# Query rows swapped and shifted by VectorE's shuffles instead of TensorE's products

**Profiler page.** How to read it: one execution, slowest core, us unless ns; L and a number is a source line. 1 busy time by engine, 2 the same in 40 slices (tenths; PEclk the granted TensorE clock), 3 DMA queues, 4 the chain that set the end, 5 groups by cost and what they waited for, 6 DMA issues and landing times.

```text
span 149.3 us, 3066 instructions; the slowest of 8 cores (148.2 to 149.3 us)
## 1 busy us (share of the span) xinstructions
PE 144.4 (97%) x1134; PEld 139.5 (93%) x1134; DVE 101.9 (68%) x361; ACT 97.0 (65%) x181; POOL 8.4 (6%) x32
## 2 busy tenths in 40 slices
PE   7899999999999999999999899999999999999993
PEld 7788969999999999999999799999999999999992
DVE  0868799999666769732487899993878954443541
ACT  3259999999987766400436999103386788777750
POOL 1372000070000000000000000000000000000000
PEclk9999999999999999999999999999999999999999
DMA  4999960000000000000000000000000000000001
GB/s 108 210 275 305 341 247 7 0 0 4 0 0 0 7 0 0 0 0 4 0 0 4 0 0 2 0 4 0 0 0 4 0 30 12 0 0 2 4 0 35
DMA packets 2463, 6.00 MB, mean 40 GB/s; under 512 B 400, under 2 KB 1296, under 8 KB 2448
## 3 DMA queue, kind: packets, MB, share of 16 engines
q1 hardware_dynamic: 2016, 5.52, 12.4%
q10 hardware_dynamic: 432, 0.29, 0.7%
HBM read 5.54 MB, written 0.26 MB: 39 GB/s over the span
## 4 chain that ended last, share of the span: by engine, by line
PE 85%; ACT 7%; DVE 5%; issue 1%; POOL 0%; DVEq 0%; POOLq 0%
PE banks L408 39%; PE banks L365 7%; PE banks L367 7%; PE banks L366 7%; PE banks L361 5%; PE banks L754 4%; PE banks L719 4%; PE banks L972 3%; ACT r L374 2%; PE banks L699 2%; ACT r L379 2%; ACT up_hi L337 1%; PE banks L620 1%; PE banks L471 1%; DVE best_in L507 1%
## 5 line engine op out<-in xcount | busy, mean ns | idle before, releaser
L408 PE MATMUL banks<-down_raw,r 128*128 128x128 f32 x544 | 71.4, 276 | 0.2 <-DVE r L393 0.2
L408 PEld LDWEIGHTS banks<-down_raw,r 128*128 128x128 f32 x544 | 66.4, 191 | 1.6 <-DVE r L393 0.6
L374 ACT ACTIVATE r<-banks 128x512 f32<-128x512 f32 x68 | 40.8, 601 | 28.4 <-PE banks L367 26.7
L393 DVE TENSOR_TENSOR r<-r,root 128x512 f32<-128x512 f32 x64 | 43.1, 689 | 21.5 <-ACT r L379 21.2
L379 ACT ACTIVATE r<-r 128x512 f32<-128x512 f32 x68 | 42.6, 633 | 1.4
L365 PE MATMUL banks<-xT_hi,up_hi 128*128 128x256 f32 x102 | 32.5, 318 | 0.0
L367 PE MATMUL banks<-xT_hi,up_lo 128*128 128x256 f32 x102 | 28.5, 280 | 0.0
L366 PE MATMUL banks<-xT_lo,up_hi 128*128 128x256 f32 x102 | 28.5, 280 | 0.0
L365 PEld LDWEIGHTS banks<-xT_hi,up_hi 128*128 128x128 f32 x102 | 19.4, 190 | 0.0
L366 PEld LDWEIGHTS banks<-xT_lo,up_hi 128*128 128x128 f32 x102 | 19.4, 190 | 0.0
L367 PEld LDWEIGHTS banks<-xT_hi,up_lo 128*128 128x128 f32 x102 | 19.2, 188 | 0.0
(11 more groups left out here) (136 smaller groups left out, 124.6 us busy)
## 6 DMA issues: line engine op xcount, KB each, us to landing
up_raw<-up_w SPq DMA_DIRECT2D x2, 640.0 KB, 10.4
down_raw<-down_w SPq DMA_DIRECT2D x2, 640.0 KB, 13.5
attn_b<-attn_in SPq DMA_DIRECT2D x1, 649.0 KB, 14.9
up_raw<-up_w SPq DMA_DIRECT2D x1, 512.0 KB, 8.1
down_raw<-down_w SPq DMA_DIRECT2D x1, 512.0 KB, 11.8
up_raw<-up_w SPq DMA_DIRECT2D x1, 256.0 KB, 6.8
down_raw<-down_w SPq DMA_DIRECT2D x1, 256.0 KB, 11.5
out<-x SPq DMA_DIRECT2D x2, 128.0 KB, 2.0
```

What stands on the lines that cost most here:

```text
L374: nc.scalar.activation(r[:, n % NR], H[n % NH], ACT.Relu).then_inc(S["relu"], 1)
L393: nc.vector.tensor_tensor(r[:, n % NR], r[:, n % NR], weights, ALU.mult).then_inc(S["weighted"], 1)
L408: i = nc.tensor.matmul(ACC[:, s], r[:, n % NR, k, s * P:(s + 1) * P], down_raw[:, c], start=c == 0 and s == 0, stop=c == NC - 1 and s == B ...
```

**Starting point.**

| what | value |
|---|---|
| time, median of 3 runs | 151.25 us (151.23 to 151.34) |
| profiled execution, its own time | 151.1 us |
| its span (slowest core) | 149.3 us |
| PE busy | 144.4 us, 97% |
| DVE busy | 101.9 us, 68% |
| ACT busy | 97.0 us, 65% |
| POOL busy | 8.4 us, 6% |
| share of PE in the chain that ended last | 85% (ACT 7%, DVE 5%) |
| granted TensorE clock of this core | 1.000 |

**Reference program.**

```python
# layer norm (ln_w, ln_b) of x gives h; q = h @ w_q; k, v = split(h @ w_kv); 16 heads of 8 channels
q, k = rope(q, theta), rope(k, theta)          # pairs (2i, 2i+1) are turned by an angle of the position
qk = einsum('bhkd,bhqd->bhkq', q, k) * HD ** (-0.5)
t = 1.0 + qk + 0.5 * qk * qk                   # Taylor softmax
attn = t / sum(t, axis=-1)
wv = einsum('bhkq,bhqd->bhkd', attn, v)
out = merge_heads(wv) @ w_o
# and ahead of and behind it, a feed-forward of experts:
# x = x + 0.5*ffn(ln(x)); x = x + attention(ln(x)); x = x + 0.5*ffn(ln(x))
# ffn: sigmoid router, 4 of 8 groups, 8 of 64 experts; every expert is computed:
#   sum_e c_e * (relu(x @ up_e)**2 @ down_e) + relu(x @ shared_up)**2 @ shared_down
```

**Patch.**

- The query is multiplied with `w_q` once; both products with the tables of angles read it, and a `stream_shuffle` swaps the neighbouring rows of the second one. The sign moves out of the table.
- The four shifted copies of the query are made by four `stream_shuffle` of 128x256 into `later_q`, and one product of 128x1024 makes the features; TensorE's shift products go away.
- At distance 4 half of the rows are free. ScalarE sets that half to 1 (`act_a_constant`), GpSimd sets the same half of the key feature once to 1 and 0 (`pool_features`), and so the state product carries the column sums; the products with ones, their copy and the addition in the normalisation go away.
- The key features are made by four instructions with the factor 1/8 in them, in place of one.
- The orders of all engines (the two lists and the three tables) are changed throughout.

```diff
 PE_SIDE = {
-    0: "xT:0 router:0", 1: "shared:0", 8: "xT:1", 10: "router:1", 11: "ccT:0", 28: "tables:0", 29: "ccT:1",
-    50: "hT:0", 52: "kv:0 q:0", 56: "shift:0 state:0.0", 57: "state:0.1 sums:0", 58: "outp:0", 61: "atT:0",
-    62: "y:0", 67: "xT:2", 68: "router:2", 75: "hT:1", 77: "q:1 kv:1", 78: "ccT:2", 79: "shift:1", 80: "state:1.0",
-    81: "state:1.1", 82: "sums:1 outp:1", 85: "atT:1", 86: "y:1", 92: "xT:3", 94: "router:3", 105: "ccT:3",
+    0: "xT:0 router:0", 1: "shared:0", 11: "xT:1", 13: "ccT:0", 20: "router:1", 31: "tables:0", 38: "ccT:1",
+    45: "hT:0", 47: "kv:0 q:0", 52: "state:0.0 state:0.1", 54: "outp:0", 56: "atT:0", 57: "y:0", 64: "xT:2",
+    65: "router:2", 77: "hT:1", 78: "ccT:2 q:1 kv:1", 88: "state:1.0 state:1.1", 90: "outp:1", 92: "atT:1",
+    93: "y:1", 98: "xT:3", 100: "router:3", 111: "ccT:3",
 }
 ACT_SIDE = {
-    0: "xT:0 sig:0", 1: "shared:0", 3: "high:0", 5: "high:1", 13: "xT:1", 15: "high:2", 16: "root:0", 17: "high:3",
-    18: "high:4", 19: "sig:1", 26: "sines:0", 33: "tables:0", 34: "root:1", 58: "hT:0", 60: "v:0 keys:0",
-    62: "sq:0", 64: "sums:0", 66: "atT:0", 68: "xT:2 sig:2", 78: "hT:1", 83: "v:1", 84: "root:2 sq:1", 85: "keys:1",
-    88: "sums:1", 90: "atT:1", 95: "xT:3", 97: "sig:3", 108: "root:3",
+    0: "xT:0 sig:0", 1: "shared:0", 3: "high:0", 21: "root:0", 29: "xT:1",
+    30: "high:1 sig:1 high:2 high:3 sines:0 high:4", 35: "tables:0", 42: "root:1", 49: "hT:0",
+    52: "v:0 keys:0 sq:0 constant:0", 56: "atT:0", 67: "xT:2", 68: "sig:2", 80: "hT:1", 81: "root:2", 83: "v:1",
+    84: "sq:1", 87: "keys:1", 92: "constant:1", 98: "atT:1 xT:3", 100: "sig:3", 116: "root:3",
 }
...
+    26: "kf:0 q:0 qf:0.0 qf:0.1 state:0.0 state:0.1", 28: "at:0 x2:0 norm:2", 29: "scale:2.0", 30: "scale:2.1",
+    33: "split:2",
...
+    36: "k:1", 37: "qf:1.0", 38: "qf:1.1", 39: "kf:1", 42: "state:1.0", 43: "state:1.1",
...
-        Q = SIDE[1].rearrange("p (w t) -> p w t", w=2)
-        QS = [Q, SIDE[0].rearrange("p (w t) -> p w t", w=2)]
+        Q = SIDE[1][:, 0:T]
         K = SIDE[2][:, 0:BS * D].rearrange("p (s d) -> p s d", s=BS)
         V = SIDE[3][:, 0:BS * D].rearrange("p (s d) -> p s d", s=BS)
         ST = [SIDE[2 + k][:, 0:NF // 2 * (D + 1)].rearrange("p (f w) -> p f w", w=D + 1) for k in range(2)]
-        SUMS = SIDE[0][:, 0:VW]
         OUT = SIDE[1][:, 0:BS * VW].rearrange("p (s w) -> p s w", s=BS)
...
         def pe_a_q(pe, u):
             pe.wait_ge(A["hT"], u + 1)
             pe.wait_ge(S["sig"], u + 2)
-            for w in range(2):
-                i = nc.tensor.matmul(Q[:, w], wq[:, w], hT[:, u], start=True, stop=True)
+            i = nc.tensor.matmul(Q, wq, hT[:, u], start=True, stop=True)
             i.then_inc(A["qp"], 1)
 
...
-            ve.tensor_tensor(q_parts[:], Q, tab_q[:], ALU.mult).then_inc(A["q_read"], 1)
+            ve.tensor_tensor(q_parts[:], bc(Q, 1, [P, 2, T]), tab_q[:], ALU.mult).then_inc(A["q_read"], 1)
             dve.wait_ge(A["q_read"], u + 1)
+            own.done(ve.stream_shuffle(q_parts[:, 1], q_parts[:, 1], [p ^ 1 for p in range(32)]))
             ve.tensor_tensor(qr[:, u], q_parts[:, 0], q_parts[:, 1], ALU.add).then_inc(A["qrot"], 1)
 
...
             products = kf[:, 1:ND].rearrange("p f s (h e) -> p f (s h) e", e=HD)
-            nc.vector.tensor_tensor(products, bc(keys, 1, [P, ND - 1, BS * HEADS, HD]), later, ALU.mult)\
-                .then_inc(A["kf"], 1)
+            dve.wait_ge(A["kf_set"], 1)
+            nc.vector.scalar_tensor_tensor(out=products[:, ND - 2, :, 0:HD // 2], in0=keys[:, :, 0:HD // 2], scalar=1.0 / HD,
+                                           in1=later[:, ND - 2, :, 0:HD // 2], op0=ALU.mult, op1=ALU.mult)
+            for d in range(ND - 2):
+                i = nc.vector.scalar_tensor_tensor(out=products[:, d], in0=keys, scalar=1.0 / HD,
+                                                   in1=later[:, d], op0=ALU.mult, op1=ALU.mult)
+            i.then_inc(A["kf"], 1)
 
...
-        def pe_a_shift(pe, u):
-
-            pe.wait_ge(A["qrot"], u + 1)
-            if u:
-                pe.wait_ge(S["root"], CB + 1)
-            for d in range(1, ND):
-                i = nc.tensor.matmul(QS[(d - 1) // 2][:, (d - 1) % 2], shift[:, d - 1], qr[:, u], start=True, stop=True)
-            i.then_inc(A["shifted"], 1)
-
         def dve_a_query_features(dve, u, k):
-            dve.wait_ge(A["shifted"], u + 1)
-            if u and k == 0:
-                dve.wait_ge(A["outp"], u)
-            nc.vector.tensor_tensor(qf[:, 1 + 2 * k:3 + 2 * k], QS[k], bc(qr[:, u], 1, [P, 2, T]), ALU.mult)\
-                .then_inc(A["qf_a" if k == 0 else "qf_b"], 1)
+
+            ve = nc.vector
+            if k == 0:
+                dve.wait_ge(A["qrot"], u + 1)
+                if u:
+                    dve.wait_ge(A["qf_a"], u)
+                for d in range(1, ND):
+                    i = ve.stream_shuffle(later_q[:, d - 1], qr[:, u], [p // HD * HD + (p + d) % HD for p in range(32)])
+                i.then_inc(A["shuffled"], 1)
+            else:
+                dve.wait_ge(A["shuffled"], u + 1)
+                if u:
+                    dve.wait_ge(A["outp"], u)
+                ve.tensor_tensor(qf[:, 1:ND], later_q[:], bc(qr[:, u], 1, [P, ND - 1, T]), ALU.mult)\
+                    .then_inc(A["qf_a"], 1)
+
+        def act_a_constant(act, u):
+            act.wait_ge(A["qf_a"], u + 1)
+            nc.scalar.activation(qf[:, ND - 1], qf[:, ND - 1], ACT.Identity, bias=free_half, scale=used_half)\
+                .then_inc(A["qf_b"], 1)
 
...
-        def pe_a_sums(pe, u):
-            pe.wait_ge(A["v"], u + 1)
-            pe.wait_ge(A["qf_b"], u + 1)
-            for s in range(BS):
-                i = nc.tensor.matmul(SUMS, ones[:], va[:, u, s], start=(s == 0), stop=(s == BS - 1))
-            i.then_inc(A["sums_p"], 1)
-
-        def act_a_sums(act, u):
-            act.wait_ge(A["sums_p"], u + 1)
-            nc.scalar.activation(sums[:, u], SUMS, ACT.Copy).then_inc(A["sums"], 1)
 
...
-            dve.wait_ge(A["sums"], u + 1)
-            ve.tensor_tensor(total[:], OUT, bc(sums[:, u], 1, [P, BS, VW]), ALU.add).then_inc(A["out_read"], 1)
-            dve.wait_ge(A["out_read"], u + 1)
-            own.done(ve.reciprocal(rz[:], total[:, :, D:VW]))
+            ve.reciprocal(rz[:], OUT[:, :, D:VW]).then_inc(A["rz"], 1)
+            dve.wait_ge(A["rz"], u + 1)
             heads = lambda ap: ap.rearrange("p s (h e) -> p s h e", e=HD)
-            ve.tensor_tensor(heads(at[:, u]), heads(total[:, :, 0:D]), bc(rz[:], 3, [P, BS, HEADS, HD]), ALU.mult)\
+            ve.tensor_tensor(heads(at[:, u]), heads(OUT[:, :, 0:D]), bc(rz[:], 3, [P, BS, HEADS, HD]), ALU.mult)\
                 .then_inc(A["at"], 1)
 
         def pe_a_atT(pe, u):
             pe.wait_ge(A["at"], u + 1)
-            pe.wait_ge(A["sums"], u + 1)
+            if u:
+                pe.wait_ge(S["root"], CB + 1)
...
+        def pool_features(pool):
+
+            pool.wait_ge(lo_ready, len(PIECES))
+            pool.wait_ge(S["up"], WHOLE_UP)
+            free = kf[:, ND - 1].rearrange("p s (h e) -> p (s h) e", e=HD)
+            nc.gpsimd.memset(free[:, :, HD // 2:HD // 2 + 1], 1.0)
+            nc.gpsimd.memset(free[:, :, HD // 2 + 1:HD], 0.0).then_inc(A["kf_set"], 1)
 
...
-            for w, turned in ((0, 1.0), (1, -1.0)):
-                i = ve.tensor_scalar(wide[:, w].rearrange("p s (h e) -> p s h e", e=HD),
-                                     bc(tab_k[:, :, w], 2, [P, BS, HEADS, HD]), turned, None, ALU.mult)
+            for w in range(2):
+                i = ve.tensor_copy(wide[:, w].rearrange("p s (h e) -> p s h e", e=HD),
+                                   bc(tab_k[:, :, w], 2, [P, BS, HEADS, HD]))
```

More of the change, by code:

```diff
@@ L121 @@
 ROUTER_IN = (P, E, E)
-ATTN_IN = (2 * D, 2 * D, D, (ND - 1) * P, VW, 1, 1)
+ATTN_IN = (D, 2 * D, D, VW, 1, 1, 1, 1)
 ANGLES_IN = (KT, KT, KT, 1)
@@ L205, in build @@
         attn_b = sb("attn_b", [P, sum(ATTN_IN)])
-        wq, wkv, wo, shift, mask, lnw, lnb = cut(attn_b, ATTN_IN)
-        wq = wq.rearrange("p (w d) -> p w d", w=2)
+        wq, wkv, wo, mask, lnw, lnb, used_half, free_half = cut(attn_b, ATTN_IN)
         wkv = wkv.rearrange("p (w d) -> p w d", w=2)
-        shift = shift.rearrange("p (k d) -> p k d", d=P)
         angles_b = sb("angles_b", [P, sum(ANGLES_IN)])
@@ L256, in build @@
         tab_q = sb("tab_q", [P, 2, T])
-        attn_room = sb("attn_room", [P, 31, P])
+        attn_room = sb("attn_room", [P, 29, P])
         a_stats = sb("a_stats", [P, BS, 6])
@@ L260, in build @@
         a_small = sb("a_small", [P, 3, BS])
-        va = sb("va", [P, CB, BS, VW])
-        qf, kf, rmat, total, k_ext = room(up_raw, [
+        va = sb("va", [P, CB, BS, D + 1])
+        later_q = sb("later_q", [P, ND - 1, T])
+        qf, kf, rmat, k_ext = room(up_raw, [
             ("f t", dict(f=ND, t=T)), ("f s d", dict(f=NF, s=BS, d=D)), ("f w", dict(f=NF, w=VW)),
```

(34 more changed lines are left out.)

**Effect.** The kernel now needs 3.5% less time.

The kernel after the change takes 146.04 us (median of 4 runs, 146.02 to 146.08), the kernel before, measured with it, 151.3 us. The ratio is 0.9653, with a 95% interval of 0.9636 to 0.967: 5.3 us or 3.5% faster. The span of the profiled core went from 149.3 to 144.2 us.

A forecast was written before the change was run, and what follows sets the result against it. The prediction took TensorE to bound the kernel: 151.25 us, less 5.5 for removed products, plus 0.5 for new waiting, less 0.5 for the early order, near 145.7 us, range 144.4 to 147.4.

The forecast's parts named there:

- About 5.5 us leave TensorE, all on the chain.: TensorE, both batches' attention: removed shift, query and sums products lie on the chain, 2.75 us per batch, about 5.5 us.
- A shuffle costs like an addition, net 1.9 us of VectorE per batch.: VectorE, each batch: five shuffles at 424 ns, 2.1 us; with changed key and query features, net about +1.9 us.
- At most about half a microsecond of new waiting: Second batch's attention: VectorE's work moves later, but TensorE has downs and ten orders between; at most about 0.5 us waiting.
- The early move of ScalarE's weight splits gives back up to a microsecond.: Between 8 and 21 us: four of five ScalarE weight splits leave, which may give back up to a microsecond.
- The strongest way to the other side: VectorE: shuffles cost say 1.5 us each, output product over 7 us later per batch, near 153 us; chance slower 0.04.
- two terms of half a microsecond with opposite signs: In the sum: +0.5 us for new waiting at the attention, -0.5 us for the order changed early on ScalarE.

**Why the prediction was right.**

The prediction was 145.7 us, between 144.4 and 147.4 us; the kernel took 146.04 us. **The main cause of the gain is TensorE's time for the removed products.** Put back as dead work into the new kernel, with their results unread, they brought it from 146.1 to 146.3 us up to 150.86 us. An account of the distances between matmul starts ("work" is the usual distance of each product, "waits" is all that is over) gives 5.3 us less TensorE work and only 0.1 us less of waits, as means of eight cores. The new order is the condition: the new products in the old order took 152.75 us, more than the kernel before.

- *"About 5.5 us leave TensorE, all on the chain."* Measured 5.3 us: 16 records of shift and 4 of query at 0.216 us, and 8 of sums at 0.123 us. The estimate took the chain's longer piece (1.83 us) for both batches; the other was 1.73 us. Right.
- *"A shuffle costs like an addition, net 1.9 us of VectorE per batch."* A shuffle takes 443 to 451 ns, but one follows the other after 0.35 us, so the four in a row and the one alone take 1.95 us of busy time per batch, not 2.1. Right in size, slightly dear. The terms as given add up to 1.8 us and not 1.9; the groups of the changed work add up to about 1.6 us per batch. VectorE's busy time rose only by 1.2 us in all, since the weighing of the results fell from 43.1 to 41.6 us; its mean stayed at 687 to 689 ns, so more of it must overlap.
- *"At most about half a microsecond of new waiting, since TensorE has downs to do meanwhile, and ten orders of other work stand between the query product and the second state product."* TensorE's waits rose by 0.6 us between 80 and 100 us and 0.3 us between 50 and 70 us: the size was 0.9 us instead of 0.5, so this step missed. The reason given was the weak part. On VectorE's path ahead of the query features there was no room: with every shuffle done twice (3.5 us of VectorE) TensorE's waits at the two attentions rose by 3.5 us, and the kernel took 150.74 us, 4.5 us more. And the number of places does not protect by itself: with the new products in the old lists but ten places between query and state product, TensorE still waited 5.1 us between 80 and 100 us.
- *"The early move of ScalarE's weight splits gives back up to a microsecond."* In the first 20 us TensorE's waits fell from 3.2 to 2.4 us as a mean of the cores, and up to 50 us from 3.8 to 3.05 us on the slowest core: the size is right. The way there is not shown. Between 8 and 21 us the slowest core's ScalarE is as busy as before (11.70 and 11.68 us) and TensorE issues 64 matmuls where it had 65, so what ScalarE had given up it filled with other work. Part of what is called waits there is TensorE itself at half pace on the slowest core (0.43 us from start to start where 0.216 is usual). The gain comes with the order, as the old products in the new order show it too; which of the early moves made it was not tried.
- *The strongest way to the other side was put down to a dear shuffle.* The shuffles were cheap; what would have made the change a loss is the order. With the new products in the old order the kernel took 152.75 us, ratio 1.0049 (1.0016 to 1.0083), with 11.4 us of waits against 4.6 in the kernel before: all of the 5.3 us and more was given back, nearly all of it at the two attentions (7.5 us of waits there against 1.2), where TensorE waited for VectorE. About 0.5 us of that is a granted clock at its lower level for 3.4 us. The new order with the old products gave next to nothing, 151.35 us, ratio 0.9952 (0.991 to 0.9993). So the gain of products and order together is 5.3 us, where one alone loses 1.0 us and the other gains 0.4 us by medians. The removed TensorE time is what is gained; the new order is what keeps it from being given back. The prediction took the order as given and did not price this. Its forecast is right for the reason it gave first, the removed products; that two terms of half a microsecond with opposite signs came out larger by about the same amount is luck.

What stays open is which part of the new order does it. In the old lists TensorE meets four downs in a row (35 to 38) two ups behind the query product of the second batch, whose weighing stands on VectorE behind the block with the query and the keys; the new lists put ups between them. That fits the waits of downs for VectorE (3.5 us with the second batch's attention moved later in the old lists), but no run changed the lists alone.

**What to carry to other kernels.**

Work taken from the engine that sets the time is worth its full length on the chain only if the engine that takes it over keeps up with its deadlines: price both, and look at the second one in the stretch, not over the span. A cheap test of the room left is to do the new work twice with the second result unread; here 3.5 us of it made TensorE wait 3.5 us more, though VectorE's share of the span was 71%. When work changes engines in a kernel of fixed order, the order has to be made anew with it; each half by itself said little about the whole. And when a piece is moved in such an order, what reads its result has to move with it: a router moved six places later without its reader was followed by a new wait of 2.9 us, which only that run has.

**What the runs showed of the hardware that was not expected.**

- Independent shuffles of 128x256 overlap: 0.45 us each, but a new one every 0.35 us, and the mask's load (10 to 20 ns) delays nothing.
- The four shuffles and the 128x1024 product after them (1.22 us) took 2.7 us of the chain in the kernel with the new products in the old order (1.48 and 1.22 us). Before, it was two products of 684 ns from PSUM, 1.4 us, and 1.8 us of TensorE.
- With the new products in the old order the granted clock was 0.91 over the stretch of 80 to 100 us on six of eight cores: 3.4 us at the lower level (1.2 GHz), after TensorE had stood still for 2.0 us. It was 1.00 there on all cores before and after the change. A core that had it lost 1.6 us against the usual distances while it lasted, but only about 0.5 us in the stretch, as later waits became shorter. On two cores with nearly the same waits it stayed at 1.00; why is open.
- In seven of the eight profiles the slowest core is one whose first products run at half pace until about 10 us (in two cases 13.5 us), 0.43 us from start to start instead of 0.216, although its granted clock is 1.00 in that stretch. (On two other cores with this pace the rows do show the lower level, for 3.4 us from about 7 us on.) What decides which cores do this is open.
